# A recurrent stage of a graph network: another order of its 72 work items

**Profiler page.** How to read it: one execution, slowest core, us unless ns; L and a number is a source line. 1 busy time by engine, 2 the same in 40 slices (tenths; PEclk the granted TensorE clock), 3 DMA queues, 4 the chain that set the end, 5 groups by cost and what they waited for, 6 DMA issues and landing times.

```text
span 883.9 us, 16921 instructions
## 1 busy us (share of the span) xinstructions
PE 810.6 (92%) x4890; PEld 627.4 (71%) x4890; DVE 680.9 (77%) x1649; ACT 644.4 (73%) x1473; POOL 210.1 (24%) x266
## 2 busy tenths in 40 slices
PE   7798998988899999999999597999999998999895
PEld 6684335988778789998777235666667674599895
DVE  5779796777698989778568985888888886666785
ACT  3465686555697877778555495999999997857697
POOL 5440000110000202000004805455445530115400
PEclk8999998999999999999999798999999999999998
DMA  5260001000000000000000006664556530000023
GB/s 144 68 248 0 0 1 47 1 0 1 25 0 1 24 2 1 1 1 1 0 1 1 0 0 151 136 144 105 130 122 142 129 86 0 1 1 2 13 84 96
DMA packets 37797, 42.26 MB, mean 48 GB/s; under 512 B 5360, under 2 KB 23920, under 8 KB 37232
## 3 DMA queue, kind: packets, MB, share of 16 engines
q1 hardware_dynamic: 36320, 41.17, 18.5%
q10 hardware_dynamic: 1296, 0.42, 0.2%
q0 software_dynamic: 128, 0.00, 0.0%
HBM read 12.21 MB, written 4.19 MB: 19 GB/s over the span
## 4 chain that ended last, share of the span: by engine, by line
PE 52%; DVE 20%; ACT 17%; issue 8%; SPq 1%; ACTq 1%; DMA 1%; DVEq 0%
PE bank L1174 49%; ACT ring L1071 7%; DVE ring L723 2%; PE bank L1423 2%; ACT hl_hi L1008 2%; DVE ring L758 1%; DVE hl_lo L768 1%; ACT y_hi L1028 1%; DVE pts L810 1%; DVE ring L792 1%; ACT spl L1104 1%; DVE hl_hi L766 1%; ACT att_out L1087 1%; ACT ring L989 1%; SPq L400 1%
## 5 line engine op out<-in xcount | busy, mean ns | idle before, releaser
L1051 ACT ACTIVATE ring<-bank,bl 128x512 f32<-128x512 f32 (+1 forms) x252 | 153.6, 650 | 56.3 <-PE bank L1174 55.6
L1071 ACT ACTIVATE ring<-ring,den 128x256 f32<-128x256 f32 x256 | 127.4, 502 | 15.2 <-DVE den L792 15.1
L792 DVE CUSTOM_DVE_ANT_0 ring<-bank,mbias 128x256 f32<-128x256 f32 x256 | 96.4, 419 | 27.6 <-PE bank L1174 27.5
L1174 PE MATMUL bank<-hl_hi,w_hi 128*128 128x512 f32 (+1 forms) x252 | 93.5, 371 | 2.9 <-DVE hl_lo L768 2.9
L1174 PE MATMUL bank<-hl_lo,w_hi 128*128 128x512 f32 (+1 forms) x252 | 93.3, 370 | 0.0
L1174 PE MATMUL bank<-hl_hi,w_lo 128*128 128x512 f32 (+1 forms) x252 | 93.2, 370 | 0.0
L514 POOL CAST stk<-spl 32x1024 fp32r<-32x1024 f32 x64 | 66.1, 1033 | 80.3 <-DVE spl L828 70.8
L1423 PE MATMUL bank<-ident,ring 128*128 128x128 f32 x512 | 79.1, 278 | 4.6 <-DVE pts L810 1.8
L1174 PE MATMUL bank<-stk 128*128 128x256 f32 x256 | 72.4, 366 | 7.8 <-DVE den L792 6.0
L1174 PEld LDWEIGHTS bank<-stk 128*128 128x128 f32 x256 | 41.2, 193 | 36.8 <-DVE den L792 20.6
L1423 PEld LDWEIGHTS bank<-ident,ring 128*128 128x128 f32 x512 | 58.3, 142 | 11.5 <-DVE pts L810 7.3
(11 more groups left out here) (236 smaller groups left out, 2250.5 us busy)
## 6 DMA issues: line engine op xcount, KB each, us to landing
stk<-spl SPq DMA_DIRECT2D x192, 128.0 KB, 2.4
ring<-in_x_tok SPq DMA_DIRECT2D x32, 128.0 KB, 2.4
X<-in_x_feat SPq DMA_DIRECT2D x4, 1024.0 KB, 8.7
out_x<-ring SPq DMA_DIRECT2D x32, 128.0 KB, 1.8
ring<-in_wih_t SPq DMA_DIRECT2D x4, 256.0 KB, 2.8
ring<-in_whh_t SPq DMA_DIRECT2D x4, 256.0 KB, 3.4
adjs<-in_adj SPq DMA_DIRECT2D x1, 256.0 KB, 2.7
adjt<-in_adj_t SPq DMA_DIRECT2D x1, 256.0 KB, 3.3
```

Source lines behind the costliest of these rows:

```text
L792: ins = dve.tensor_tensor_reduce(pr(j0)[:, h * N:(h + 1) * N], bank[3 + j0 % 2][:, h * N:(h + 1) * N], mbias[:, r, h, :], -1.0, -NEG, ALU. ...
L1051: act.activation(ring[:, 2 * gate + u, 0:width], bank[2 * gate + u][:, 0:width], ACT.Tanh if gate == 2 else ACT.Sigmoid, bias=bl[:, p - 1, ...
L1071: ins = act.activation(pr(j0)[:, h * N:(h + 1) * N], pr(j0)[:, h * N:(h + 1) * N], ACT.Exp, scale=-1.0, bias=den[:, j0, h:h + 1], accum_ou ...
L1174: return pe.matmul(o, l, r, start=first, stop=last)
```

**Old kernel.**

| what | value |
|---|---|
| median of 3 runs | 888.54 us (886.74 to 889.58) |
| the profiled execution, its own time | 885.74 us |
| its span | 883.9 us |
| TensorE matmuls busy | 810.6 us (92%) |
| VectorE busy | 680.9 us (77%) |
| ScalarE busy | 644.4 us (73%) |
| GpSimd busy | 210.1 us (24%) |
| mean granted TensorE clock | 0.976 |

**Task.**

```python
for p in range(1, MAX_SKIP + 1):
    nw = Tv // p
    wins = h[:, :nw * p, :].reshape(Bv * nw, p, Hd)
    last = _lstm_last(Wih[p - 1], Whh[p - 1], bih[p - 1], bhh[p - 1], wins)
    idx = jnp.arange(nw) * p + (p - 1)
    h = h.at[:, idx, :].set(last.reshape(Bv, nw, Hd))
# one step of _lstm_last
g = x_t @ Wih.T + h @ Whh.T + bias
i, f, gg, o = jnp.split(g, 4, axis=-1)
c = sigmoid(f) * c + sigmoid(i) * tanh(gg)
h = sigmoid(o) * tanh(c)
```

**Change tried.** The list of items.

The list is written out; each word is p, i, g, c. The set of items and the work of each stay the same, and `NTH`, the cell slots and the wait counts are worked out from the list as before.

```diff
-        def steps(p, i, *groups):
-            return [(p, i, g, c) for g in groups for c in range({1: 4, 2: 2, 3: 2, 4: 1}[p])]
-
-        def spread(many, few):
-            out, j = [], 0
-            for a, x in enumerate(many):
-                out.append(x)
-                while j < len(few) and (j + 1) * len(many) <= (a + 1) * len(few):
-                    out.append(few[j])
-                    j += 1
-            return out
-
-        ITEMS = steps(1, 0, 0, 1) + steps(2, 0, 0, 1) + spread(steps(2, 1, 0, 1), steps(1, 0, 2, 3)) + steps(2, 0, 2, 3)
-        ITEMS += spread(steps(2, 1, 2, 3), steps(3, 0, 0, 1)) + steps(3, 1, 0, 1) + steps(3, 2, 0, 1)
-        ITEMS += steps(3, 0, 2, 3) + steps(3, 1, 2, 3) + steps(3, 2, 2, 3)
-        for i in range(4):
-            ITEMS += steps(4, i, 0, 1, 2, 3)
+        def row(text):
+            return [tuple(int(x) for x in word) for word in text.split()]
+
+        ITEMS = row("1000 1001 1002 1003 2000 2001 1010 2100 1011 1012 2101 1013")
+        ITEMS += row("2010 1020 2011 1021 2110 1022 1023 2111 2020 1030 2021 1031 2120 1032 1033")
+        ITEMS += row("2030 2121 2031 2130 3000 2131 3001 3100 3010 3101 3011 3200 3110 3201 3111")
+        ITEMS += row("3020 3210 3021 3211 3120 3030 3121 3031 3220 3130 3221 3131")
+        ITEMS += row("4000 3230 4010 3231 4100 4020 4110 4030 4200 4120 4210 4130")
+        ITEMS += row("4300 4220 4230 4310 4320 4330")
```

**Forecast.** The prediction took TensorE to bound the recurrent stretch. Waits at the start and around 2131, less the old gap and the gain at the end, gave 4.5 + 4 - 2.4 - 2 = 4 us slower, 892 us, range 887 to 897 us.

**After the run.** New time over old: 1.0081, so slower.

The changed kernel takes 894.76 us (median of 8 runs, 889.5 to 897.97) against 887.89 us before (8 runs): a ratio of 1.0081, 95% interval 1.0055 to 1.0106, or 6.9 us slower. The profiled execution took 897.97 us, 3.2 us above its median, while that of before lies 2.2 us under its own. So the two traces differ by more (spans 896.1 and 883.9 us) than the medians do.

What follows compares the result with a forecast made beforehand.

Steps and rivals of the forecast that it cites:

- the one of 2.4 us at 306 us: TensorE's gap where VectorE lags behind a run of first steps during GpSimd's weight conversion; forecast to go, 2.4 us less.
- 2000 waits 1.9 us and 2001 2.7 us: Start of the new order: 2000 needs 1001's hidden state, 2001 needs 1003's; TensorE waits about 4.5 us.
- The same rule: At the start, an item waits until VectorE delivers the hidden state it needs; forecast for 2000 and 2001, about 4.5 us.
- 3000's state comes too late for 3100: Around 2131: 3000's state finishes only in 2131's round, and GpSimd's p = 4 conversion slows VectorE; 4 us counted with neighbours.
- The end gains 2 us: At the end, GpSimd's group 0 sum no longer slows VectorE's last rounds; the last state comes 2 us earlier.
- The way to the other side: Waits around 2131 under 1 us and 5 us gained at the end: sum -2 us, 886.5 us.

**Why the prediction was right.**

The kernel became slower, as forecast (892 us, most likely slower by over 0.3%, range 887 to 897 us; measured 894.76 us against 887.89 us, and 896.3 us when measured again), and mainly by the mechanism forecast: **the written-out list asks for hidden states before VectorE can deliver them, and TensorE, which bounds this stretch, stands still.** Its waits for hidden states grew from 3.1 us, in three waits, to 10.7 us in seven. (The four digits of an item are p, i, g and c, as in the list.) With 2000 and 2001 put back behind more first steps the ratio to the kernel before fell from 1.0081 to 1.0020; with GpSimd's weight conversion for p = 4 postponed by nine items it was 1.0055; with both it was 0.9967, 884.08 us, the loss undone.

- *No matmul is saved, only gaps can go, and the one of 2.4 us at 306 us goes.* It went, but only by half. In that stretch 36 matmuls run without a gap, yet 2031 waits 1.0 us behind GpSimd's conversion for p = 3, now at 318 us; beside it a VectorE product took 1.76 us and a cast 1.40 us instead of 0.68 and 0.42 us. That the conversion makes this wait is read from the trace; no run moved it. The term of 2.4 us should have been 1.4 us.
- *2000 waits 1.9 us and 2001 2.7 us, about 4.5 us.* They waited 0.79 and 2.59 us, 3.4 us. 2001's wait was right. 2000's was too large because I let TensorE reach it at 243 us, counted at full speed; the last matmul ahead of it started at 244.25 us, since in the first 4 us of the stretch the granted clock was 0.57 and only 15 matmuls ran. In both traces of the kernel with matmuls added in its waits the stretch began at full clock, and there 2000 waited 2.0 us, as forecast.
- *The same rule a few items later was overlooked.* 2011 needs the state of 1013, which VectorE finishes within the round of 2010; only 1020, 2.1 us of matmuls, lies between 2010 and 2011. It waited 1.46 us. So the start cost 4.8 us of waits, close to the 4.5 forecast, by luck: two errors cancel.
- *3000's state comes too late for 3100, and the conversion beside it stretches VectorE's operations: 4 us.* 0.89 us at 2131 and 3.55 us at 3100 make 4.4 us. Both parts of the reason held: with the conversion elsewhere 2131 still waited 0.89 us and 3100 0.68 us, so 2.9 us of 3100's wait is the conversion and the rest the order. A VectorE sum of two 512-column inputs took 1.75 us beside GpSimd and 0.69 us without. The Trainium skill, GPSIMD Engine Reference, section "Specifications", says that GpSimd shares its SBUF interfaces with VectorE and contends with VectorE instructions of two SBUF inputs; the trace agrees, with these two numbers.
- *The end gains 2 us.* 2.3 us: from the start of the last recurrent matmul to the last state 9.7 us instead of 12.1 us. GpSimd's sum of group 0 now lies under TensorE's work, and the VectorE operations that it stretched to 1.77 us take 0.68 us. No run moved that sum alone.
- *Left out of the sum: the clock, and the restart behind each wait.* Behind the waits for 2000 and 2001 the granted clock fell to 0.79 over 8 us, in two traces of the changed kernel, and the 18 matmuls of 2001 and 1010 took 5.85 us instead of the 4.20 us at full clock, some 1.6 us more. Behind 3100's 3.55 us wait it fell to 1.2 GHz (0.50) in the first trace but not in the second, and that made 2.0 us between the two. Each wait also costs some 0.25 us beyond its length, so four more waits cost 1 us. Filling the two long waits with matmuls that nothing reads gave 894.26 us beside 896.3 us on the same chip; the intervals overlap, so the share of the clock is read from traces and not shown in the time.

The sum forecast was 4 us; the medians say 6.9 us, and 7.9 us when measured again. The traces add up: waits 10.7 - 3.1 = 7.6 us, restarts 1 us, the low clock at 250 us 1.6 us, less 2.3 us at the end, make some 8 us, and some 10 us with the low clock behind 3100. Measured from the first recurrent matmul to the last state, the two traces are 8.4 us (without that low clock) and 10.7 us (with it) longer than the trace of before. So the sum was too small chiefly by the clock and the restarts, which it put at nothing, and by the 1 us of the gap that stayed. The way to the other side that I named, waits under 1 us around 2131 and 5 us gained at the end, failed on both of its conditions (4.4 us, 2.3 us).

**What to carry to other kernels.**

When a bound engine runs items in a fixed order, check each dependence by the round in which the producer's result is finished, not by the distance in the list: here a state is finished only in the round of the next item, so a long item right behind the producer and a short one ahead of the consumer make a wait. So does a run of short items: VectorE's states of the first steps came 2.4 us apart and TensorE's matmuls for one take 2.1 us, so VectorE falls behind with each. Place background work that slows the producer where the chains have slack: the same conversion left TensorE without a gap at 338 us of the kernel before, and made 2.9 us of wait here. A list can be good in most places and lose by a few: with the start and the conversion mended the written-out order took 884.08 us against 886.43 us before (ratio 0.9967). Part of that may not be the order's: in the traces 1.3 us of it is the first item's clock, and why that differed is not shown.

**What the runs showed of the hardware that was not expected.**

The same 3.55 us of idle TensorE was followed by a granted clock of 0.50 in one execution and of 1.00 in another, so one trace does not tell what such a wait costs. Shorter waits can be followed by a low clock too: in both traces of the filled kernel a wait of 2.0 us came behind a stretch at full clock, and soon behind it 512-column matmuls went from 0.40 to 0.63 us (granted clock 0.60 and 0.64 from 246 to 250 us). In the changed kernel, where waits of 0.79 and 2.59 us lie 2 us of work apart, the granted clock was 0.79 over the 8 us behind them. The start of the stretch, with the same program ahead of it, ran at a granted clock of 0.57 to 0.60 in some traces and of 1.00 in others. Beside GpSimd it was not only VectorE's operations of two inputs that grew: a cast of one 512-column input took 1.40 us instead of 0.42 us.
